# Attention's pairs overlapped across three engines, and a new order of work in the last of three convolution layers

### What is the reference?

```python
# 6250 nodes, 106250 edges sorted by dst, 256 features
x = layernorm(x + L0(x, edge_attr_64, W, A, src, dst))   # attention
#   z = h @ W.T
#   logits = z[src] @ a_src + z[dst] @ a_dst + e_feat @ a_e
#   e = leaky_relu(logits, 0.2)
#   m = segment_max(e, dst);  ex = exp(e - m[dst])
#   denom = segment_sum(ex, dst)
#   out = segment_sum(ex / denom[dst] * z[src], dst)
x = layernorm(x + L1(x, ...))
#   h = x @ W_in + b_in
#   three times: agg = segment_sum(h[src], dst) / deg
#                h = relu(agg @ W_agg[l] + h @ W_self[l] + b_hid[l])
#   out = h @ W_out + b_out
x = layernorm(x + L2(x, ...));  x = layernorm(x + L3(x, ...))
```

### Which lines change?

In attention ScalarE makes the copies of the turned weights, and its other work in a pair is reordered. VectorE adds the sums of a pair two pairs later. The denominator is no longer accumulated by the exponent but is column 256 of the product, since that column of the gathered rows holds ones. The factor `keep` has two slots. In the last inner layer (`final`) the steps of `turn` and `product` and ScalarE's order of `widen` and `keep` change.

```diff
@@ attention, VectorE
-                def add_last(sl, b):
-                    cell = acc[:, bass.ds(b, 1), 0:F].rearrange("p a w -> p (a w)")
-                    return dve.scalar_tensor_tensor(cell, cell, keep_old[:, :], sums[:, bass.ds((1 - sl) * 512, F)],
+                def add_sums(sl, b):
+                    cell = acc[:, bass.ds(b, 1), :].rearrange("p a w -> p (a w)")
+                    return dve.scalar_tensor_tensor(cell, cell, keep[:, bass.ds(sl, 1)], sums[:, bass.ds(sl * 512, F + 1)],
                                                     ALU.mult, ALU.add)
+                def add_degree(b):
+                    at = bass.ds(b, 1)
+                    return dve.tensor_tensor(degree[:, at], degree[:, at], joined[:, :], ALU.add)
...
                         dve.wait_ge(logit_ready, n + 1)
+                        step.issue(add_degree(b_last))
...
                                                  accum_out=tmax[:, :]).then_inc(logit_ready, 1)
+                        dve.wait_ge(sums_ready, n + 1)
+                        dve.wait_ge(added, n + 1)
+                        add_sums(sl, b_second).then_inc(added, 1)
                         dve.wait_ge(logit_ready, n + 2)
+                        dve.wait_ge(w_ready, n + 1)
...
-                        dve.wait_ge(w_ready, n + 1)
                         dve.wait_ge(shifted_ready, n + 2)
                         dve.scalar_tensor_tensor(leaky[:, :, :], shifted[:, :, :], ALPHA, shifted[:, :, :],
                                                  ALU.mult, ALU.max).then_inc(leaky_ready, 1)
-                        dve.wait_ge(sums_ready, n + 1)
-                        add_last(sl, b_last).then_inc(added, 1)
-                        for half in range(2):
-                            dve.wait_ge(turned, n * 2 + half + 1)
-                            js = slice(half * J // 2, (half + 1) * J // 2)
-                            dve.tensor_copy(w_e[:, js, :], w_turned[:, js, :]).then_inc(w_e_ready, 1)
-                        dve.wait_ge(keep_ready, n + 1)
-                        den = acc[:, at_b, F:F + 1].rearrange("p a w -> p (a w)")
-                        step(dve.scalar_tensor_tensor(den, den, keep[:, :], wsum[:, :], ALU.mult, ALU.add))
-                        dve.wait_ge(added, n + 2)
-                        step(dve.tensor_scalar(keep_old[:, :], keep[:, :], 1.0, None, ALU.mult))
-                        dve.wait_ge(counted, n + 2)
-                        step(dve.tensor_tensor(degree[:, at_b], degree[:, at_b], joined[:, :], ALU.add))
@@ attention, ScalarE (after shifted)
-                        act.wait_ge(leaky_ready, n + 2)
-                        act.wait_ge(m_ready, n + 1)
-                        act.activation(w[:, :, :], leaky[:, :, :], ACT.Exp, bias=mneg[:, :], scale=1.0,
-                                       accum_out=wsum[:, :]).then_inc(w_ready, 1)
-                        act.wait_ge(fell_ready, n + 1)
-                        act.activation(keep[:, :], fell[:, :], ACT.Exp).then_inc(keep_ready, 1)
                         act.wait_ge(pen_ready, n + 1)
                         act.activation(enters[:, :, :], pen[:, :, :], ACT.Identity, bias=1.0, scale=1.0 / BIG,
                                        accum_out=joined[:, :]).then_inc(counted, 1)
+                        act.wait_ge(fell_ready, n + 1)
+                        act.wait_ge(added, n + 2)
+                        act.activation(keep[:, bass.ds(sl, 1)], fell[:, :], ACT.Exp).then_inc(keep_ready, 1)
+                        act.wait_ge(leaky_ready, n + 2)
+                        act.wait_ge(m_ready, n + 1)
+                        act.activation(w[:, :, :], leaky[:, :, :], ACT.Exp, bias=mneg[:, :], scale=1.0).then_inc(w_ready, 1)
+                        for half in range(2):
+                            act.wait_ge(turned, n * 2 + half + 1)
+                            js = slice(half * J // 2, (half + 1) * J // 2)
+                            act.activation(w_e[:, js, :], w_turned[:, js, :], ACT.Copy).then_inc(w_e_ready, 1)
@@ attention, TensorE
-                        pe.wait_ge(added, n + 1)
+                        pe.wait_ge(added, n + 2)
...
-                            last = nc.tensor.matmul(sums[:, bass.ds(sl * 512, F)], w_e[:, j, :], rows[:, s, j, 0:F],
+                            last = nc.tensor.matmul(sums[:, bass.ds(sl * 512, F + 1)], w_e[:, j, :], rows[:, s, j, 0:F + 1],
@@ last inner layer, ScalarE
-                    widen(p, 1)
+                    widen(p, 1, 2)
                     if final and (not static(p) or p >= 2):
                         keep(p - 2, 2)
-                    widen(p, 2)
+                    if final:
+                        widen(p, 3)
                     if not static(p) or p >= 1:
                         keep(p - 1, 0)
-                    widen(p, 3, 4)
+                    widen(p, *((4,) if final else (3, 4)))
                     if late:
                         wide.widen_spares(act)
                     if final and (not static(p) or p >= 1):
-                        keep(p - 1, 1)
+                        keep(p - 1, 1, (0,))
                     widen(p, 5)
+                    if final and (not static(p) or p >= 1):
+                        keep(p - 1, 1, (1,))
@@ last inner layer, TensorE
+                    slots = (18, 20, 22, 24) if final else (11, 13, 16, 19)
                     if final and (not static(p) or p >= 2):
                         for o in range(2):
-                            at[2 + 3 * o] = lambda o=o: turn(p - 2, q, 2, o)
-                            at[7 + 2 * o] = lambda o=o: product(p - 2, 2, o)
+                            at[7 + 5 * o] = lambda o=o: turn(p - 2, q, 2, o)
+                            at[14 + 2 * o] = lambda o=o: product(p - 2, 2, o)
                     if not static(p) or p >= 1:
                         for o in range(2):
-                            at[11 + 2 * o] = lambda o=o: turn(p - 1, 1 - q, 0, o)
-                            at[16 + 3 * o] = lambda o=o: product(p - 1, 0, o)
+                            at[slots[o]] = lambda o=o: turn(p - 1, 1 - q, 0, o)
+                            at[slots[2 + o]] = lambda o=o: product(p - 1, 0, o)
                             if final:
-                                at[25 + 3 * o] = lambda o=o: turn(p - 1, 1 - q, 1, o)
-                                at[31 + 3 * o] = lambda o=o: product(p - 1, 1, o)
+                                at[28 + 3 * o] = lambda o=o: turn(p - 1, 1 - q, 1, o)
+                                at[33 + 3 * o] = lambda o=o: product(p - 1, 1, o)
```

More of the change, by code:

```diff
@@ L447, in attention @@
             fell = sb("fell", [P, 1], FP32)
-            keep = sb("keep", [P, 1], FP32)
-            keep_old = sb("keep_old", [P, 1], FP32)
-            wsum = sb("wsum", [P, 1], FP32)
+            keep = sb("keep", [P, 2], FP32)
             joined = sb("joined", [P, 1], FP32)
@@ L467, in attention @@
             block = c.enter_context(nc.Block())
-            K = 7
+            K = 5
             def limits(eng, g):
@@ L519, in _ @@
                 dve.memset(degree[:, :], 0.0).then_inc(zeroed, 1)
-                dve.memset(sums[:, 512:1024], 0.0).then_inc(zeroed, 1)
-                dve.memset(keep_old[:, :], 1.0).then_inc(zeroed, 1)
-                dve.wait_ge(zeroed, 6)
+                dve.memset(sums[:, :], 0.0).then_inc(zeroed, 1)
+                dve.memset(keep[:, :], 1.0).then_inc(zeroed, 1)
+                dve.memset(joined[:, :], 0.0).then_inc(zeroed, 1)
+                dve.wait_ge(zeroed, 7)
                 dve.sem_inc(logit_ready, 1)
@@ L529, in _ @@
                 last_b = dve.alloc_register("at_dve_tile")
+                second_b = dve.alloc_register("at_dve_tile_before")
                 dve.reg_mov(npair, 0)
@@ L532, in _ @@
                 dve.reg_mov(last_b, 0)
-                def add_last(sl, b):
-                    cell = acc[:, bass.ds(b, 1), 0:F].rearrange("p a w -> p (a w)")
-                    return dve.scalar_tensor_tensor(cell, cell, keep_old[:, :], sums[:, bass.ds((1 - sl) * 512, F)],
+                dve.reg_mov(second_b, 0)
+                def add_sums(sl, b):
+                    cell = acc[:, bass.ds(b, 1), :].rearrange("p a w -> p (a w)")
+                    return dve.scalar_tensor_tensor(cell, cell, keep[:, bass.ds(sl, 1)], sums[:, bass.ds(sl * 512, F + 1)],
                                                     ALU.mult, ALU.add)
+                def add_degree(b):
+                    at = bass.ds(b, 1)
+                    return dve.tensor_tensor(degree[:, at], degree[:, at], joined[:, :], ALU.add)
                 def edge_terms(g, s, rounds):
@@ L556, in groups @@
                         b_last = dve.snap(last_b, min_val=0, max_val=NT - 1)
+                        b_second = dve.snap(second_b, min_val=0, max_val=NT - 1)
                         step = Chain(dve, steps, n * K)
@@ L583, in groups @@
```

(45 more changed lines are left out.)

### What does the profiler show before the change?

The page is one execution under the profiler, slowest core; times in us unless marked ns, Lnnn a source line. Parts: engine busy times, 40 slices in busy tenths (PEclk is TensorE's granted clock), DMA queues, the critical chain, the costliest instruction groups (busy, mean ns, idle before and its releaser), DMA issues. The chain is left out here.

```text
span 7241.1 us, 105341 instructions
## 1 busy us (share of the span) xinstructions
PE 5680.3 (78%) x28907; PEld 4250.6 (59%) x28908; DVE 3095.9 (43%) x8354; ACT 2704.2 (37%) x3899; POOL 1214.8 (17%) x1171
## 2 busy tenths in 40 slices
PE   1156666666666488887999899989888799998999
PEld 0134444444444355554788788877777556665887
DVE  7955555555555689997200200021122222223111
ACT  0022222222222257775555455544444400000565
POOL 5624444444443000000000000000000000000000
PEclk9987777777777799998999999999999899999999
DMA  4323333333332135555433334333333256665554
GB/s 135 69 76 88 91 88 93 88 88 93 88 91 74 43 130 194 194 194 162 127 119 120 111 113 123 119 107 99 100 98 101 80 190 201 195 201 159 166 168 144
DMA packets 723545, 891.16 MB, mean 123 GB/s; under 512 B 239127, under 2 KB 568323, under 8 KB 717170
## 3 DMA queue, kind: packets, MB, share of 16 engines
q1 hardware_dynamic: 669394, 740.52, 32.4%
q0 software_dynamic: 54048, 149.34, 7.6%
HBM read 697.58 MB, written 192.05 MB: 123 GB/s over the span
## 5 line engine op out<-in xcount | busy, mean ns | idle before, releaser
L2252 PE MATMUL la_sums<-two,la_wide 128*128 128x512 f32 x6174 | 1575.0, 404 | 40.7 <-ACT la_wide L2186 40.7
L2252 PEld LDWEIGHTS la_sums<-two,la_wide 128*128 128x128 f32 x6174 | 1150.3, 190 | 269.0 <-issue 41.8
L503 POOL DMA_INDIRECT at_rows<-tab_z,at_rec x832 | 842.0, 1012 | 1123.6 <-PEq L687 740.3
L2186 ACT ACTIVATE la_wide<-la_slot 128x896 fp32r<-128x896 bf16 x882 | 784.5, 943 | 630.7 <-PE la_sums L2252 542.7
L674 PE MATMUL at_w_turned<-ident,at_w 128*128 128x128 f32 x1216 | 276.5, 402 | 649.7 <-ACT at_w L637 649.7
L681 PE MATMUL at_sums<-at_rows,at_w_e 128*128 128x256 f32 x2432 | 756.2, 478 | 11.5 <-DVE at_w_e L591 8.9
L681 PEld LDWEIGHTS at_sums<-at_rows,at_w_e 128*128 128x128 f32 x2432 | 588.5, 249 | 176.0 <-issue 68.6
L1318 PE MATMUL fi_sums<-fi_comp,fi_hot 128*128 128x400 bf16 x3136 | 599.3, 334 | 98.1 <-DVE fi_comp L1266 95.6
L1266 DVE TENSOR_SCALAR fi_comp<-fi_ramp,fi_vt 128x800 bf16<-128x800 f16 x1568 | 661.9, 422 | 0.0
L674 PEld LDWEIGHTS at_w_turned<-ident,at_w 128*128 128x128 f32 x1216 | 218.8, 208 | 694.2 <-ACT at_w L637 694.2
L633 ACT ACTIVATE at_shifted<-at_logit,a_dst 128x1024 f32<-128x1024 f32 x152 | 174.4, 1147 | 1123.9 <-DVE at_tmax L569 1123.9
(11 more groups left out here) (301 smaller groups left out, 7159.5 us busy)
## 6 DMA issues: line engine op xcount, KB each, us to landing
la_slot<-d SPq DMA_DIRECT2D x432, 256.0 KB, 2.7
la_slot<-d SPq DMA_DIRECT2D x432, 192.0 KB, 2.7
d<-fi_s SPq DMA_DIRECT2D x49, 1568.0 KB, 6.0
d<-fi_t SPq DMA_DIRECT2D x49, 1536.0 KB, 6.0
fb_slot<-d SPq DMA_DIRECT2D x294, 224.0 KB, 3.1
gg_slot<-d SPq DMA_DIRECT2D x294, 224.0 KB, 2.7
at_keys<-key_row SPq DMA_DIRECT2D x104, 512.0 KB, 4.0
fb_slot<-d SPq DMA_DIRECT2D x144, 256.0 KB, 3.9
```

What stands on the lines that cost most here:

```text
L503: pool.indirect_dma_start(out=rows[:, s, j, :], out_offset=None, in_=table, in_offset=bass.IndirectOffsetOnAxis(ap=rec[:, s, j, 0:1], axis=0),
L2186: act.activation(self.wide[:, k % HALVES, :, :], a, ACT.Copy).then_inc(self.widened, 1)
L2252: last = self.nc.tensor.matmul(sums[o], self.wide[:, (s * m + o) % HALVES, v, :], two[:, t, :, :].rearrange("p k f -> p (k f)"), start=(t ...
```

### How fast was the old version?

| what | value |
|---|---|
| median of 3 runs | 7237.55 us (7235.55 to 7238.27) |
| profiled execution: own time, span | 7242.87 us, 7241.1 us |
| TensorE busy | 5680.3 us (78%) |
| VectorE busy | 3095.9 us (43%) |
| ScalarE busy | 2704.2 us (37%) |
| GpSimd busy | 1214.8 us (17%) |
| granted TensorE clock, mean | 0.914 |

### Faster or slower?

New time over old: 0.8943, so faster.

The changed kernel takes 6471.8 us (median of 4 runs, 6468.81 to 6475.93), 0.8943 of the time before (95% interval 0.8932 to 0.8954): 766 us less.

What follows compares the result with a forecast made beforehand. The prediction took attention to be bound by one pair's trip through the engines, with TensorE the limit after the change. Terms: 7237 - 470 (attention) - 70 (last inner layer) + 3 (extra column) = 6700 us, range 6590 to 6860.

Steps and rivals of the forecast that it cites:

- what bounds attention: In attention: the trip of one pair through the engines, as VectorE starts the next mask only after its copies; 12.1 us.
- TensorE's round, put at 8.8 us: In attention: transposes and first copy 2.1 us, products 5.6, logits spread 1.1 plus 0.3 gaps in two of three pairs.
- the 9.0 us a pair: In attention: the likeliest time of one pair after the change, with TensorE as the limit, against 12.1 us before.
- the 470 us: In attention: the gain forecast over all pairs, 152 x 3.1 us.
- a better clock: In attention: a denser TensorE may be granted more than 0.78, bringing VectorE's 8.2 us into force, another 100 us.
- the likeliest case: In attention: a pair takes 9.0 us with TensorE as the limit; the kernel takes 6700 us.
- VectorE's round, put at 8.2 us: In attention: mask start to leaky end 5.3 us, sums some 0.3 us, and about 2.4 us between pairs.
- the 2.4 us between pairs: In attention: VectorE's time between one pair and the next, 1.9 us of it issue where the group changes.
- what leaves VectorE: In attention: two copies and three small steps, about 2.7 us, with the wait ahead of them of 2.1 us.
- neither binds: In attention: neither ScalarE's round, about 7 us, nor the gathers, about 10.3 us per group against 13, is the limit.
- the last inner layer, put at 70 us: Last inner layer: later steps and matching copy order remove about 70 of TensorE's 90.1 us lost to uncopied turned blocks.
- the strongest way to slower: Attention and last layer: ScalarE's wait for transposes closes a pair's trip again, moved turns stall widenings; 7280 us, slower 0.02.

### Why was the prediction right in direction and too small in size?

**The main cause, stated outright.** Attention was bound by the trip of one pair of group and tile through VectorE, ScalarE and TensorE, since VectorE made the next pair's mask only behind its copies of the turned weights. The change gives the copies to ScalarE, so that the next pair's mask runs beside this pair's exponent and transposes. A pair fell from 12.11 to 7.91 us, which is 633.6 of the 766 us. With the copies put back on VectorE alone the kernel took 6851.8 us against 6471.8 us, and 371 of the 633.6 us were gone. The other 262 us of attention do not need the overlap: they were there with the copies on VectorE too. They lie in a shorter end of VectorE's round (from the last copy to the next mask 1.64 us on the mean in place of 2.89, with three small waited-for steps gone from it) and in an earlier end of the copies (3.42 us after the leaky step in place of 3.90). The last inner layer gave the rest: with its old order of work and the new attention the kernel took 6602.6 us, 131 us more.

The overlap holds only as long as nothing else leads back to the engine that starts a pair. With the add of the sums at its new place, ahead of the leaky step, and made to wait for the last pair's products, the kernel took 6954.4 us, 483 us more. In the kernel before the add stood behind the leaky step, and its waits for products were 4.9 us in all; it was not what bound that kernel.

**Right: what bounds attention, and that nothing was full.** The forecast read that no engine was busy for more than about 62% of attention's time and that the next mask waited behind the copies. The trace after shows the mask right behind the leaky step where the group stays the same, beside the exponent of the pair before.

**Wrong: TensorE's round, put at 8.8 us and said to become the limit.** By a round is meant the time that an engine needs for its own part of one pair. This is the step that failed: from it came the 9.0 us a pair and the 470 us. The pair took 7.91 us, and even so TensorE waited for new weights for 215.6 us, so it was not the limit. Two things made the term too large. It took the products at 5.6 us, from one pair; the mean of all pairs before was 4.97 us. And it kept the clock of 0.78 that the waits had brought about. With fewer waits the granted clock was 0.92, a mix with far more of 2.4 than of 1.2 GHz; the products took 4.04 us on the mean (3.73 us in most pairs) and the transposes 1.26 in place of 1.82 us. With 1.5 us from the transposes to the first product and 0.9 us for the spread of logits, weighted as in the forecast, TensorE's round is about 6.5 us. (The forecast's own terms, 2.1 and 5.6 us and two thirds of 1.4 us, give 8.6 and not 8.8 us.) That TensorE's activity sets the clock was then shown in the kernel before: with 16 useless transposes a pair in its waits the clock rose from 0.78 to about 0.91. The Trainium skill says the same in "TensorE: Matmul & The Clock Gate", Part 1: "the default state is throttled, and activity releases the throttle". The trace agrees, with 0.78, 0.81, 0.92 and 1.00 as TensorE idled less. The forecast named a better clock as a possibility and priced it at 100 us, but left it out of the likeliest case.

**Wrong: VectorE's round, put at 8.2 us.** Its terms, 5.3, 0.3 and 2.4 us, add up to 8.0 us. With half of the gathers left out the kernel ran at 6.79 us a pair, so the round is at most that: 5.40 us where the group stays and 7.44 us where it changes. The term that was too large is the 2.4 us between pairs. In the kernel before, three small steps at the end of each round were waited for one by one; without them the next mask follows at once within a group, and where the group changes the gap is 1.9 us in that run, most of it issue, which makes 1.3 us on the mean. The forecast also put what leaves VectorE at about 2.7 us with a wait of 2.1 us ahead of it. In the trace before the wait is 2.09 us and the copies and small steps behind it span 2.15 us (1509.03 to 1511.18), 4.2 us together; the forecast's sum does not use this figure.

**Wrong: "neither binds", said of the gathers.** The forecast set 10.3 us of gathers against 13 us a group, the pace that its own 9.0 us a pair gives. The group fell to 11.5 us (1195.1 us over 104), and a gather took 1080 ns on the mean in place of 1012, which with the 0.3 us between gathers is 11.0 us a group. With half of the gathers left out the kernel took 6303.9 us, 168 us less, at 6.79 us a pair and a clock of 1.00. So the gathers are the limit now: without them as the limit a pair would have taken 1.1 us less.

**The right mechanism with the wrong size: the last inner layer, put at 70 us.** TensorE's waits for ScalarE's copies of turned blocks, 90.1 us, were all removed, not most of them. And behind each wait of about 4 us TensorE ran slower: the spare products (from `la_wide_spare`) took 506 ns on the mean before and 389 ns after, 1.6 us over the 14 of a pair of tiles. The layer got 5.7 us a pair of tiles shorter (137.6 us over 24), some 4 us of it the wait and the rest faster work at a clock that rose from 0.95 to 1.00. This term fell short by 68 us and attention's by 164 us.

**Right: the strongest way to slower did not happen.** ScalarE's waits for the transposes ahead of its two copies were 157.8 us over the span, about 1 us a pair, and did not close the pair's trip again. The moved turns did not stall the widenings either: TensorE's waits for widened counts were 41.0 us, where they had been 40.7 us.

**Left open.** How far the 168 us of the left out gathers are their issue on GpSimd, and how far their data, was not separated. Which of the smaller changes made the 262 us was not taken apart, and an add one pair late behind the leaky step, the old place, was not tried in the changed kernel. What the denominator as column 256 is worth by itself was not tried; the prediction put its cost at 3 us.

### What carries over to other kernels?

When a change removes idle time from TensorE, do not price what is left by durations measured between the waits: take the same operation's duration from a stretch of the same trace in which the engine is dense. Take a term from the mean of all rounds and not from one: here one pair's products took 5.60 us and the mean pair's 4.97. When pairs of work overlap, follow every dependence that leads back to the engine that starts the next pair, since one of them, at the wrong place, takes back more than half of the gain. A run that puts one piece back also shows what the other pieces are worth without it: here 262 us needed no overlap. Then recompute each engine's own round at the new pace, the "idle" ones too: an engine at 10.3 us is no margin once the pace is 11.5 us.

### What did the runs show of the hardware that was not expected?

- Work with no use made the kernel faster: 16 extra transposes a pair in TensorE's waits took 61 us off the kernel before, by a granted clock of 0.90 to 0.91 in place of 0.78.
- The price of a dependence depends on itself through the clock. A loop whose pieces sum to 9.1 us in the trace after ran at 11.07 us a pair once it was closed, as the clock went from 0.92 to 0.81 and the products from 4.04 to 5.11 us on the mean.
- Small steps that are waited for at the end of a round seem to cost more than their run time: about 0.5 us of work on VectorE stood in 3.5 us from the last copy to the next mask at a change of group, and in 1.5 us within a group; in the kernel without them, with the copies still on VectorE, it was 2.3 and 0.3 us (means of all pairs). Other small changes lie between the two kernels too.
- A gather's time on GpSimd depends on what VectorE does beside it. In the trace after, the 445 gathers that ran beside no long VectorE step, or beside the logits alone, took 0.96 us at most. All 91 that met the mask together with the leaky step or the logits took over 1.1 us, up to 2.14 us. With VectorE denser, the mean rose from 1012 to 1080 ns.
- ScalarE took 597 ns for a copy of 128x512 out of PSUM, VectorE 692 ns.
